# q's second half through ScalarE's queue, with a bound, a copy of v, the residual and an addition moved and four identity products out

## The chip, the cores and the metric

The kernel runs on 8 cores of one Trainium2 chip. Each core takes one of the eight batch items and does all of its work; the cores exchange nothing. The metric is the device time of one execution on the slowest core, in microseconds (us). Differences of 0.3% (0.41 us here) and less can't be told from no change.

A core has five engines with instruction rows of their own: PE (TensorE, matrix products), DVE (VectorE), ACT (ScalarE), POOL (GpSimd) and SP (SyncE, which in this kernel only issues transfers). They wait for each other by semaphores. Transfers are carried out by 16 DMA engines per core.

## The reference, cut to what matters

```
h = layernorm(x)                              # x: 8 x 1024 x 128
q, k, v = h Wq' + bq, h Wk' + bk, h Wv' + bv  # 4 heads of 32
s = clip(q k' / sqrt(32), -10, 10);  s = where(adj == 0, -10, s)   # adj: 1024 x 1024
out = softmax(s) v Wo' + bo + h               # residual
x = x + layernorm(out) * gamma + beta         # "x1" below
h = layernorm(x)                              # "x2" below
w = softmax of the two largest of h Wg + bg + bias, spread over 8 experts
y = sum over experts e of w[e] * (relu(h W1[e] + b1[e]) W2[e] + b2[e])
return x + y
```

## The kernel before, in words

**Tiling.** Rows of x stand on the 128 partitions in 8 chunks of 128, in two halves of 4 chunks (512 columns where tokens lie along the free axis). Attention runs in 16 steps i (G = 16): two query halves, and in each of them the 8 key chunks. A step makes the scores of its 128 keys against 512 queries for all four heads, in two pairs of heads.

**A step, by engine.** PE makes the scores (L522). DVE clips each pair of heads against a bound (L944): the bound is made from the adjacency mask, so that a masked score comes out as the lowest value. ACT takes the exponential of each pair (L757). Two steps later PE sums the exponentials over keys (L532) and multiplies them with v (L542); ACT turns the sum into its reciprocal by a logarithm (L764) and an exponential (L770); a step after that DVE normalises the step's context (L959), and POOL adds it to the half's context (L357). Products that need more precision than one fast pass are split into an upper and a lower part (hi and lo).

**stack_q and stack_k.** The scores use q and k with their upper and lower parts stacked on the partitions, four groups of 32 rows. The first halves are stacked by PE with copies behind it; the second halves (512 columns) are written to their place by transfers from SBUF to SBUF, four for each of q and k, 256 KB each: two from the upper part (q_hi, written by ACT, L740), two from the lower part (q_lo, written by DVE, L909). stack_q's second half is needed by the scores of step 8, the first of the second query half.

**SP's row** is the queue of nearly all transfers, in this order: x, constants, mask loads 0 to 3, half of w1, the four of stack_k, mask load 4, the other half of w1, mask load 5, the four of stack_q, mask loads 6 and 7, four pieces of w2, and at the end the output in four quarters (L321). A mask load is 512 KB and holds two key chunks, that is two steps. Loads 4 to 7 belong to the second query half: steps 8 and 9 use load 4.

**Bounds.** POOL makes those of loads 0, 1, 3, 4, 6 and 7, one key chunk at a time (L376), at set places in its row; DVE makes those of load 2 (behind step 1) and 5 (behind step 7), both chunks at once (L929).

**Between attention and experts.** When the first query half is done, PE projects its context (L554), DVE adds the residual (L964), takes its statistics (L971, L975); POOL shifts and scales in three operations (L331, L335, L339) and adds x (L347, "first_x1"); DVE takes statistics again, and writes x2 (L1003). PE transposes x2 (L563, turn_x2), ACT copies it (L778, L779), PE makes the gates, DVE chooses the experts. All of this is woven into steps 11 to 15 of the second half. Ahead of turn_x2, PE multiplies the identity with itself, four products (keep_warm, L584), twice. They write a bank that nobody reads until the next real product goes there.

**The experts**: 8 experts for each of the two halves of tokens; PE up (L650), ACT relu (L810), DVE weights (L1133), ACT and POOL or DVE split (L818, L466, L1141), PE down (L691, L694); ACT copies the result (L824) in two quarters for each half.

**The order of the work** is written out by hand: one block of code for each engine, with a loop over the steps, in which conditions on i put the extra work at its place. What stands in an engine's row is done in that order.

Of the kernel before, what the change touches and what calls it, by code (L numbers as in the profile page):

```python
# [6 lines left out]
F32 = mybir.dt.float32  # L7
# [10 lines left out]
DH = D // H  # L18
# [44 lines left out]
RELU_IN_PSUM = (*range(3, E), *range(E + 2, NQ * E))  # L63
BOUND_AT = {1: 2, 7: 5}
BOUNDS_BY_POOL = (0, 1, 3, 4, 6, 7)
# [15 lines left out]
def build(nc, t):  # L81
    ctx = ExitStack()
    with ctx:
# [126 lines left out]
        s_T, s_Te, s_proj = sem("s_xT"), sem("s_xT_copied"), sem("s_projected")  # L210
        s_hi, s_lo, s_v = sem("s_qk_upper"), sem("s_qk_lower"), sem("s_v")
        s_turned = sem("s_heads_turned")
# [42 lines left out]
        def _(sp):  # L255
# [8 lines left out]

            def stack_end(which, count, done):

                for lower, ready in enumerate((s_hi, s_lo)):
                    sp.wait_ge(ready, count)
                    for g in ((lower, lower + 2) if which else (2 * lower, 2 * lower + 1)):
                        sp.dma_start(stack[which][DH * g:DH * (g + 1), :, QC:].bitcast(F32),  # L270
                                     parts[which][lower][:, QC:].bitcast(F32)).then_inc(done, 16)

# [16 lines left out]
            load_w1(0)  # L289
            stack_end(1, 3, s_stk)  # L290
            load_adj(4)
            load_w1(1)
            load_adj(5)
            stack_end(0, 4, s_stq)
            load_adj(6)
            load_adj(7)
            for i in range(W_PIECES):
# [16 lines left out]
            for c in range(NQ):  # L314
                spread_weights(c)
            for i in range(2 * NQ):

                c, half = divmod(i, 2)
                cols = slice(QC // 2 * half, QC // 2 * (half + 1))
                sp.wait_ge(s_ye, i + 1)  # L320
                sp.dma_start(t["out"][:, QC // 2 * i:QC // 2 * (i + 1)], ysb[c][:, cols]).then_inc(s_out, 16)  # L321
# [3 lines left out]
        def _(pool):  # L325
# [111 lines left out]
            for i in range(LAG_NORM + 1, G + LAG_NORM):  # L437
                if i == 15:
                    pool.wait_ge(s_x2, 1)
                add_context(i - LAG_NORM)  # L440
                if i in W1_PARTS_AT:
                    weight_parts(W1_PARTS_AT[i])
                if i == 11:
                    add_beta()
                if i == 14:
                    pick_rows()
                if i == 12:
                    shift_and_scale(0)
                    shift_and_scale(1)
                if i == 13:  # L450
                    shift_and_scale(2)
                    first_x1()
                if i in W2_PARTS_AT:
                    weight_parts(W_PIECES + W2_PARTS_AT[i])
                if i in BOUND_BY_POOL_AT:
                    make_bound(BOUND_BY_POOL_AT[i])
                if i == 17:
                    pool.wait_ge(s_b2, 16)
                    into_parts(b2_raw[:, :], [part[:, :] for part in b2], 2 * W_PIECES)
# [17 lines left out]
        def _(pe):  # L477
# [57 lines left out]
            def context(g):  # L535
                qc, k = chunk_of(g)
                if g == 0:
                    pe.wait_ge(s_v, 2)
                if g >= 2:
                    pe.wait_ge(s_pc, g - 1)  # L540
                for h in range(H):
                    q = pe.matmul(pctx[g % 2][DH * h:DH * (h + 1), :], v[:, k, DH * h:DH * (h + 1)],  # L542
                                  probs[g % 3][:, h, :], start=True, stop=True)
# [80 lines left out]
            context(G - 2)  # L624
            keep_warm(KEEP_WARM)
            turn_x2(0)
# [99 lines left out]
        def _(act):  # L726
# [16 lines left out]
            def copy_stack(which, h):  # L743
                act.wait_ge(s_turned, turned_at(which, h))
                act.activation(stack[which][:, h, 0:QC], stack_banks[which][h], ACT.Copy).then_inc(s_stA, 1)

            def copy_v(c, bank, count):
                act.wait_ge(s_proj, count)
# [71 lines left out]
            def copy_y(c):  # L820
                act.wait_ge(s_dn, (c + 1) * E)
                for half in range(2):
                    cols = slice(QC // 2 * half, QC // 2 * (half + 1))
                    act.activation(ysb[c][:, cols], down_bank[c][:, cols], ACT.Copy).then_inc(s_ye, 1)  # L824

            def copy_x1():
# [5 lines left out]
            for i in range(G):  # L832
# [13 lines left out]
                exp(i, 1)  # L846
                if i == 1:
                    copy_v(1, pctx[0], 5)
                if i == 2:
                    upper_part(0, 1, misc, 6)  # L850
                if LAG_INV <= i < 15:
                    one_over_sums(i - LAG_INV)
# [30 lines left out]
        def _(dve):  # L883
# [30 lines left out]
            def copy_stack(which, h):  # L914
                dve.wait_ge(s_turned, turned_at(which, h))
                dve.tensor_scalar(stack[which][:, h, 0:QC], stack_banks[which][h], 1.0, None, ALU.mult)\
                    .then_inc(s_stD, 1)

            def output_bias():

# [11 lines left out]
            def clip(g, pair):  # L932

                qc, k = chunk_of(g)
                if pair == 0:
                    if g // ADJ_KT in BOUNDS_BY_POOL:
                        dve.wait_ge(s_boundp, ADJ_KT * BOUNDS_BY_POOL.index(g // ADJ_KT) + g % ADJ_KT + 1)
                    elif g % ADJ_KT == 0:
                        dve.wait_ge(s_bound, list(BOUND_AT.values()).index(g // ADJ_KT) + 1)
                if g >= 2:  # L940
# [148 lines left out]
            for i in range(G):  # L1089
                clip(i, 0)  # L1090
                if i == 0:
                    copy_stack(1, 3)
                if i == 3:
                    lower_part(0, 1, misc, 4)
                if i == G - 1:
                    stats3(0)
                clip(i, 1)
                if i == 12:
                    stats2(0)
                if i == 0:  # L1100
# [3 lines left out]
                if i in BOUND_AT:  # L1104
                    make_bound(BOUND_AT[i])
                if i == 11:
                    residual(0)
            norm3(0)
# [93 lines left out]
```

## Time and profile before

| | |
|---|---|
| time, median of 3 runs | 135.84 us (135.61 to 135.98) |
| the profiled execution's own time | 135.71 us |
| its span, first to last instruction of the slowest core (core 6) | 133.8 us |
| spans of the 8 cores | 133.1 to 133.8 us |
| mean granted TensorE clock of the cores | 0.996 to 1.000 |
| busy, share of the span | PE 92%, DVE 79%, POOL 77%, ACT 76% |
| chain that ended last, by engine | PE 38%, POOL 22%, DVE 14%, DMA 10%, issue 8%, ACT 4% |

The times of rows are microseconds from the start of the span of core 6. The share of busy time is a mean over stages that differ: loading and first projections until about 15, attention in steps until about 72, the experts until 131, the output. The chain that ended last is followed back from the last instruction, at each step to what released it, so it names the work that set the end.

### The profile page before, as it was taken

The page shows a single profiled execution, that of the slowest core. Times are in us where ns is not written, and L with a number is a line of the kernel's source. Part 1 is how long each engine was busy: PE and PEld are TensorE (multiplying, and loading weights), DVE is VectorE, ACT ScalarE, POOL GpSimd, SP SyncE. Part 2 cuts the span into 40 slices and gives each one's busy share as a digit, 9 for nine tenths or more (in the row PEclk, how much of TensorE's full clock was granted, in tenths as well). Part 3 has the DMA queues.
Part 4 walks back from the last instruction along what each step waited for, and adds up shares of the span by engine and source line. Part 5 has one row for each costly group of instructions (what it writes and reads, how often), then busy time and mean ns, then how long its engine had stood idle before and what let it go on. Part 6 is the DMA issues. An engine that isn't in the chain of part 4 may idle for free.

```text
span 133.8 us, 2139 instructions; the slowest of 8 cores (133.1 to 133.8 us)
## 1 busy us (share of the span) xinstructions
PE 123.3 (92%) x669; PEld 73.0 (55%) x669; DVE 106.0 (79%) x210; ACT 101.9 (76%) x168; POOL 103.3 (77%) x90
## 2 busy tenths in 40 slices
PE   5869979999997999998989999998999999999990
PEld 5837456323333333523334656786888667888860
DVE  1588979599999999899893857599945386989980
ACT  3138568989997999789987299199897399688821
POOL 7418999959998999999988969979969255433570
PEclk9999999999999999999999999999999999999999
DMA  4989639999999200000000002891000005940002
GB/s 127 216 205 333 200 80 135 139 354 213 145 222 386 72 0 0 0 2 5 0 0 0 0 0 31 89 306 56 2 0 0 0 10 164 225 160 0 0 0 78
DMA packets 6122, 13.23 MB, mean 99 GB/s; under 512 B 704, under 2 KB 1360, under 8 KB 6112
## 3 DMA queue, kind: packets, MB, share of 16 engines
q1 hardware_dynamic: 6112, 13.11, 40.8%
q8 instruction: 5, 0.08, 0.3%
q14 instruction: 5, 0.04, 0.1%
HBM read 10.45 MB, written 0.56 MB: 82 GB/s over the span
## 4 chain that ended last, share of the span: by engine, by line
PE 38%; POOL 22%; DVE 14%; DMA 10%; issue 8%; ACT 4%; SPq 1%; ACTq 0%; POOLq 0%; DVEq 0%
PE scores L650 12%; POOL ctxs L357 8%; DMA adj<-in_adj 7%; POOL adj L376 6%; PE pden L691 6%; PE pden L694 3%; PE pctx L691 3%; POOL w_lo L364 3%; DMA xall<-in_x 3%; DVE st L971 2%; DVE weighted L1133 2%; ACT relu L810 2%; DVE clipped L944 2%; POOL xall L416 2%; PE pctx L694 1%
## 5 line engine op out<-in xcount | busy, mean ns | idle before, releaser
L466 POOL TENSOR_TENSOR hid_lo<-weighted,hid_hi 128x512 fp32r<-128x512 f32 x23 | 29.7, 1311 | 13.6 <-ACT hid_hi L818 13.6
L944 DVE SCALAR_TENSOR_TENSOR clipped<-scores,adj 128x1024 f32<-128x1024 f32 x32 | 37.8, 1215 | 2.5 <-ACT probs L757 1.4
L757 ACT ACTIVATE probs<-clipped 128x1024 f32<-128x1024 f32 x32 | 33.6, 1052 | 4.9 <-DVE clipped L944 4.1
L376 POOL TENSOR_SCALAR adj<-adj 128x512 f32<-128x512 int32 x12 | 23.2, 1950 | 5.3 <-DVE xn L900 3.1
L522 PE MATMUL scores<-stack_q,stack_k 128*128 128x512 f32 x64 | 20.0, 425 | 2.7 <-DVE clipped L944 1.5
L357 POOL TENSOR_TENSOR ctxs<-ctxs,part_ctx 128x512 f32<-128x512 f32 x14 | 18.1, 1290 | 2.4 <-DVE part_ctx L959 1.2
L522 PEld LDWEIGHTS scores<-stack_q,stack_k 128*128 128x128 f32 x64 | 10.5, 188 | 16.7 <-DVE clipped L944 13.4
L818 ACT ACTIVATE hid_hi<-weighted 128x512 fp32r<-128x512 f32 x32 | 18.5, 637 | 0.0
L542 PE MATMUL pctx<-probs,v 128*32 128x512 f32 x128 | 16.7, 594 | 0.5 <-DVE part_ctx L959 0.5
L532 PE MATMUL pden<-probs,ones 128*32 128x512 f32 x128 | 17.0, 605 | 0.0
L810 ACT ACTIVATE scores<-scores,consts 128x512 f32<-128x512 f32 x22 | 13.7, 663 | 2.9 <-PE scores L650 2.9
L1133 DVE TENSOR_TENSOR weighted<-scores,spread 128x512 f32<-128x512 f32 x22 | 14.0, 678 | 1.6 <-DMA spread<-comb_rows_dram 1.1
L650 PE MATMUL scores<-x_hi,w_hi 128*128 128x512 f32 x32 | 13.3, 415 | 0.4 <-DVE weighted L1133 0.4
L650 PE MATMUL scores<-x_lo,w_hi 128*128 128x512 f32 x32 | 12.5, 391 | 0.0
L650 PE MATMUL scores<-x_hi,w_lo 128*128 128x512 f32 x32 | 12.5, 391 | 0.0
L1141 DVE TENSOR_TENSOR hid_lo<-weighted,hid_hi 128x512 fp32r<-128x512 f32 x9 | 10.6, 1181 | 0.7 <-ACT hid_hi L818 0.7
L364 POOL TENSOR_TENSOR w_lo<-w_raw,w_hi 128x512 fp32r<-128x512 f32 x8 | 10.3, 1289 | 0.7
L770 ACT ACTIVATE rden<-lnden 128x512 f32<-128x512 f32 x16 | 9.9, 622 | 0.1
L542 PEld LDWEIGHTS pctx<-probs,v 128*32 128x32 f32 x128 | 3.9, 110 | 10.4 <-issue 7.8
L959 DVE TENSOR_TENSOR part_ctx<-pctx,rden 128x512 f32<-128x512 f32 x14 | 9.5, 679 | 0.0
L764 ACT ACTIVATE lnden<-pden 128x512 f32<-128x512 f32 x16 | 9.3, 583 | 0.0
L584 PE MATMUL misc<-ident 128*128 128x128 f32 x42 | 7.0, 332 | 1.6 <-POOL ident L391 1.6
(165 smaller groups left out, 204.3 us busy)
## 6 DMA issues: line engine op xcount, KB each, us to landing
adj<-in_adj SPq DMA_DIRECT2D x8, 512.0 KB, 11.6
spread<-comb_rows_dram SPq DMA_DIRECT2D x12, 256.0 KB, 6.4
w_raw<-in_w SPq DMA_DIRECT2D x2, 512.0 KB, 10.8
w_raw<-in_w SPq DMA_DIRECT2D x4, 256.0 KB, 10.3
xall<-in_x SPq DMA_DIRECT2D x2, 256.0 KB, 3.4
stack_k<-k_hi SPq DMA_DIRECT2D x2, 256.0 KB, 4.9
stack_k<-k_lo SPq DMA_DIRECT2D x2, 256.0 KB, 7.2
stack_q<-q_hi SPq DMA_DIRECT2D x2, 256.0 KB, 9.1
```

The lines of the kernel that those rows point to most:

```text
L357: pool.tensor_tensor(ctxs[qc][:, :], ctxs[qc][:, :], part_ctx[g % 2][:, :], ALU.add).then_inc(s_add, 1)
L376: pool.tensor_scalar(bound[:, qc, k, :], adj[:, qc, k, :], 0, HALF, ALU.is_equal, ALU.subtract)\
L466: pool.tensor_tensor(hid[n % HIDS][1][:, k, :], act_m[n % HIDS][:, k, :], hid[n % HIDS][0][:, k, :].bitcast(F32), ALU.subtract).then_inc(( ...
L522: q = pe.matmul(sc[pair][:, i, :], stack[1][:, h, P * k:P * (k + 1)], stack[0][:, h, QC * qc:QC * (qc + 1)], start=True, stop=True)
L532: q = pe.matmul(pden[DH * h:DH * (h + 1), :], ones[:, :], probs[g % 3][:, h, :], start=True, stop=True)
L542: q = pe.matmul(pctx[g % 2][DH * h:DH * (h + 1), :], v[:, k, DH * h:DH * (h + 1)], probs[g % 3][:, h, :], start=True, stop=True)
L650: q = pe.matmul(sc[n % 2][:, k, :], w[:, e, cols], x[:, :], start=(at == 0), stop=(at == 2))
L757: act.activation(probs[g % 3][:, heads, :], clipped[g % 2][:, heads, :], ACT.Exp, scale=-CLIP / HALF)\
L810: act.activation(relu_of(n, k), sc[n % 2][:, k, :], ACT.Relu, bias=b1[:, e * HC + k:e * HC + k + 1]).then_inc(s_relu, 1)
L818: act.activation(hid[n % HIDS][0][:, k, :], act_m[n % HIDS][:, k, :], ACT.Copy).then_inc(s_hh, 1)
L944: dve.scalar_tensor_tensor(out=clipped[g % 2][:, heads, :], in0=sc[pair][:, :, :], scalar=HALF, in1=bound[:, qc, k, :].unsqueeze(1).to_bro ...
L1133: dve.tensor_tensor(act_m[n % HIDS][:, k, :], relu_of(n, k), weight, ALU.mult)\
```

## The change

Line numbers of the code after are a few higher than those of before. In the diff "..." stands where lines are left out.

```diff
-BOUND_AT = {1: 2, 7: 5}
+BOUND_AT = {7: 5}
+FIRST_BOUND = 2
...
@ SP's row
             load_adj(4)
             load_w1(1)
             load_adj(5)
-            stack_end(0, 4, s_stq)
             load_adj(6)
+            sp.wait_ge(s_stq, STACK_LOADS * 16)
             load_adj(7)
...
-            for i in range(2 * NQ):
+            for i in range(2 * NQ - 1):
...
@ POOL's row
-                add_context(i - LAG_NORM)
+                if i != 13:
+                    add_context(i - LAG_NORM)
...
                 if i == 13:
                     shift_and_scale(2)
                     first_x1()
+                    add_context(i - LAG_NORM)
@ PE's row
                 if g == 0:
-                    pe.wait_ge(s_v, 2)
+                    pe.wait_ge(s_v, 1)
                 if g >= 2:
                     pe.wait_ge(s_pc, g - 1)
+                elif g == 0:
+                    pe.wait_ge(s_vd, 1)
...
             context(G - 2)
-            keep_warm(KEEP_WARM)
             turn_x2(0)
@ ACT's row
+            def stack_q_end(lower):
+                act.wait_ge((s_hi, s_lo)[lower], 4)
+                for g in (2 * lower, 2 * lower + 1):
+                    act.dma_start(stack[0][DH * g:DH * (g + 1), :, QC:].bitcast(F32),
+                                  parts[0][lower][:, QC:].bitcast(F32)).then_inc(s_stq, 16)
...
+                    if c == NQ - 1 and half == 1:
+                        act.wait_ge(s_ye, 2 * NQ)
+                        act.dma_start(t["out"][:, QC * c + QC // 2:QC * (c + 1)], ysb[c][:, cols]).then_inc(s_out, 16)
...
                 exp(i, 1)
-                if i == 1:
-                    copy_v(1, pctx[0], 5)
                 if i == 2:
                     upper_part(0, 1, misc, 6)
+                    stack_q_end(0)
+                if i == 3:
+                    stack_q_end(1)
@ DVE's row
                 clip(i, 0)
                 if i == 0:
                     copy_stack(1, 3)
+                    make_bound(FIRST_BOUND)
+                if i == 2:
+                    copy_v(1, pctx[0], 5)
...
                 clip(i, 1)
                 if i == 12:
+                    residual(0)
                     stats2(0)
...
-                if i == 11:
-                    residual(0)
```

What it does, part by part:

1. The four transfers of stack_q's second half are issued by ACT instead of SP: the two of q_hi behind its writing at step 2, the two of q_lo behind the second exponential of step 3. SP issues mask load 6 directly behind load 5, and waits for all four of stack_q ahead of load 7.
2. DVE makes the bound of load 2 in step 0, between its last stack copy and the second clip, instead of behind step 1.
3. The second copy of v is DVE's (step 2, between the clips) instead of ACT's (step 1).
4. The residual of the first half is added behind both clips of step 12 instead of ahead of them.
5. POOL's addition of step 10's context stands behind first_x1 instead of ahead of the third shift-and-scale operation.
6. The four identity products between the context of step 14 and turn_x2 are gone.
7. ACT issues the last quarter of the output itself, behind its copy.

How the rows of instructions read, first ACT's around steps 1 to 3, before and after. "DMA" is an issue; q_hi is the upper part of q's second half.

```order
L757 ACTIVATE probs<-clipped 128x1024
L749 ACTIVATE v<-pctx 128x512
L757 ACTIVATE probs<-clipped 128x1024
L764 ACTIVATE lnden<-pden 128x512
L757 ACTIVATE probs<-clipped 128x1024
L740 ACTIVATE q_hi<-misc,consts 128x512
L770 ACTIVATE rden<-lnden 128x512
```

```order
L768 ACTIVATE probs<-clipped 128x1024 x2
L775 ACTIVATE lnden<-pden 128x512
L768 ACTIVATE probs<-clipped 128x1024
L744 ACTIVATE q_hi<-misc,consts 128x512
L755 DMA stack_q<-q_hi 32x4x512 x2
L781 ACTIVATE rden<-lnden 128x512
L768 ACTIVATE probs<-clipped 128x1024
L775 ACTIVATE lnden<-pden 128x512
L768 ACTIVATE probs<-clipped 128x1024
L755 DMA stack_q<-q_lo 32x4x512 x2
L781 ACTIVATE rden<-lnden 128x512
```

The copy of v is out of ACT's row, and four issues are in, two ahead of the reciprocal of step 0, two ahead of that of step 1.

SP's row in the same part of the program, before and after (adj is a mask load, w_raw a piece of w1 or w2):

```order
L270 DMA stack_k<-k_lo 32x4x512 x2
L263 DMA adj<-in_adj 128x1024
L275 DMA w_raw<-in_w 128x1024
L263 DMA adj<-in_adj 128x1024
L270 DMA stack_q<-q_hi 32x4x512 x2
L270 DMA stack_q<-q_lo 32x4x512 x2
L263 DMA adj<-in_adj 128x1024 x2
```

```order
L271 DMA stack_k<-k_lo 32x4x512 x2
L264 DMA adj<-in_adj 128x1024
L276 DMA w_raw<-in_w 128x1024
L264 DMA adj<-in_adj 128x1024 x3
L281 DMA w_raw<-in_w 128x512 x4
```

Mask loads 5, 6 and 7 now follow each other; the wait for stack_q, which this listing doesn't show, stands ahead of the last of them.

DVE's row at steps 11 and 12, before and after (res is the residual's sum):

```order
L959 TENSOR_TENSOR ctxs<-pctx,rden 128x512
L964 TENSOR_TENSOR res<-misc,xn 128x512
L944 SCALAR_TENSOR_TENSOR clipped<-scores,adj 128x1024 x2
L971 BN_STATS st<-res 128x6 x4
L975 BN_AGGR mv<-st 128x2 x4
```

```order
L979 TENSOR_TENSOR ctxs<-pctx,rden 128x512
L964 SCALAR_TENSOR_TENSOR clipped<-scores,adj 128x1024 x2
L984 TENSOR_TENSOR res<-misc,xn 128x512
L991 BN_STATS st<-res 128x6 x4
L995 BN_AGGR mv<-st 128x2 x4
```

The residual has changed places with step 12's two clips.

## Rows read from the trace of the kernel before

**Rows 1.** Chain of waits: start us, us, what.
```profile
20.68 9.60 DMA adj<-in_adj
...
70.84 1.09 PE misc L584 x8
```

**Rows 2.** Timeline, POOL: start, us, line, op, tiles, count, idle before.
```profile
30.35 3.81 POOL L376 TENSOR_SCALAR adj<-adj 128x512 f32<-128x512 int32 x2 [1.79 <-DMA adj<-in_adj]
...
42.31 1.92 POOL L376 TENSOR_SCALAR adj<-adj 128x512 f32<-128x512 int32 x1 [0.45 <-DMA adj<-in_adj]
...
50.51 2.74 POOL L357 TENSOR_TENSOR ctxs<-ctxs,part_ctx 128x512 f32<-128x512 f32 x2
```

**Rows 3.** Timeline, PE, scores of steps 8 and 12.
```profile
41.41 1.15 PE L522 MATMUL scores<-stack_q,stack_k 128*128 128x512 f32 x4 [0.83 <-DMA stack_q<-q_lo]
...
54.27 1.18 PE L522 MATMUL scores<-stack_q,stack_k 128*128 128x512 f32 x4
```

**Rows 4.** Timeline, DVE, residual to x2 of the first half.
```profile
54.56 0.69 DVE L964 TENSOR_TENSOR res<-misc,xn 128x512 f32<-128x512 f32 x1 [0.46 <-PE misc L554]
55.16 2.34 DVE L944 SCALAR_TENSOR_TENSOR clipped<-scores,adj 128x1024 f32<-128x1024 f32 x2
...
66.73 0.87 DVE L971 BATCH_NORM_STATS2 st<-xall 128x6 f32<-128x128 f32 x4 [0.53 <-POOL xall L347]
...
69.63 1.11 DVE L1003 TENSOR_SCALAR x<-xall,mv,rstd 128x128 f32<-128x128 f32 x4
```

**Rows 5.** Stretches: us, busy of PE, PEld, DVE, ACT, POOL; clock, DMA share, GB/s.
```profile
20.00:28.00 8.00, 8.00 (x54) 3.55 (x53) 6.57 (x8) 7.22 (x10) 7.83 (x8) 1.00 1.06 155
28.00:30.30 2.30, 2.08 (x16) 0.88 (x16) 2.30 (x3) 2.06 (x4) 0.56 (x1) 1.00 1.03 415
30.30:41.30 11.00, 10.28 (x76) 3.40 (x64) 10.90 (x13) 10.85 (x16) 10.78 (x9) 1.00 1.06 206
...
41.40:55.10 13.70, 13.67 (x92) 5.90 (x92) 13.21 (x14) 12.78 (x18) 13.11 (x10) 1.00 0.21 79
55.10:70.80 15.70, 14.70 (x103) 4.82 (x101) 15.11 (x34) 13.57 (x22) 14.44 (x12) 1.00 0.01 2
```

**Rows 6.** Line 270, its issues in ns, and from issue to landing.
```profile
L270 SPq DMA_DIRECT2D stack_q<-q_hi x2: 559/970/1382, 26.5 to 27.1; - x2
L270 SPq DMA_DIRECT2D stack_q<-q_lo x2: 610/614/617, 28.6 to 29.2; - x2
...
DMA to landing us min/median/max: 8.5/9.9/12.0
...
L270 SPq DMA_DIRECT2D stack_k<-k_lo x2: 547/574/602, 19.4 to 20.0; - x2
...
DMA to landing us min/median/max: 6.6/7.2/7.8
```

**Rows 7.** Timeline, ACT, steps 2 and 3, and the copy of x2.
```profile
25.83 0.68 ACT L740 ACTIVATE q_hi<-misc,consts 128x512 fp32r<-128x512 f32 x1
...
27.23 1.06 ACT L757 ACTIVATE probs<-clipped 128x1024 f32<-128x1024 f32 x1 [0.19 <-DVE clipped L944]
...
72.40 0.60 ACT L778 ACTIVATE x2s<-misc 128x512 f32<-128x512 f32 x1 [0.78 <-PE misc L563]
```

**Rows 8.** Timeline, DVE, steps 0 to 3 and ahead of step 8.
```profile
15.97 0.68 DVE L916 TENSOR_SCALAR stack_k<-pden 128x512 fp32r<-128x512 f32 x1
17.54 1.23 DVE L944 SCALAR_TENSOR_TENSOR clipped<-scores,adj 128x1024 f32<-128x1024 f32 x1 [0.88 <-PE scores L522]
...
21.60 0.68 DVE L929 TENSOR_SCALAR adj<-adj 128x1024 f32<-128x1024 int32 x1
...
25.97 1.22 DVE L944 SCALAR_TENSOR_TENSOR clipped<-scores,adj 128x1024 f32<-128x1024 f32 x1 [1.43 <-ACT probs L757]
...
41.26 1.15 DVE L929 TENSOR_SCALAR adj<-adj 128x1024 f32<-128x1024 int32 x1
```

**Rows 9.** Timeline, ACT, the last copy of the output.
```profile
130.66 0.66 ACT L824 ACTIVATE lnden<-pden 128x256 f32<-128x256 f32 x2 [2.65 <-PE pden L694]
```

**Rows 10.** Line 321, the last two issues of the output, in ns.
```profile
L321 SPq DMA_DIRECT2D out_dram<-lnden x2: 332/382/432, 131.1 to 131.4; - x2
```

More of the change, by code:

```diff
@@ L210, in build @@
         s_T, s_Te, s_proj = sem("s_xT"), sem("s_xT_copied"), sem("s_projected")
-        s_hi, s_lo, s_v = sem("s_qk_upper"), sem("s_qk_lower"), sem("s_v")
+        s_hi, s_lo, s_v, s_vd = sem("s_qk_upper"), sem("s_qk_lower"), sem("s_v"), sem("s_v_by_dve")
         s_turned = sem("s_heads_turned")
@@ L263, in load_adj, with stack_k_end @@
                 sp.dma_start(adj[:, qc, k:k + ADJ_KT, :], t["adj"][:, qc, k:k + ADJ_KT, :]).then_inc(s_adj[i], 16)
-            def stack_end(which, count, done):
+            def stack_k_end():
                 for lower, ready in enumerate((s_hi, s_lo)):
[L268 to L271, printed above, removed]
+                    sp.wait_ge(ready, 3)
+                    for g in (lower, lower + 2):
+                        sp.dma_start(stack[1][DH * g:DH * (g + 1), :, QC:].bitcast(F32),
+                                     parts[1][lower][:, QC:].bitcast(F32)).then_inc(s_stk, 16)
             def load_w1(i):
@@ L289, in _ @@
             load_w1(0)
-            stack_end(1, 3, s_stk)
+            stack_k_end()
             load_adj(4)
@@ L917, in copy_stack, with copy_v @@
                     .then_inc(s_stD, 1)
+            def copy_v(c, bank, count):
+                dve.wait_ge(s_proj, count)
+                dve.tensor_scalar(v[:, TC * c:TC * (c + 1), :].rearrange("p n d -> p (n d)"), bank[:, :], 1.0, None, ALU.mult)\
+                    .then_inc(s_vd, 1)
             def output_bias():
@@ L938, in clip @@
                     elif g % ADJ_KT == 0:
-                        dve.wait_ge(s_bound, list(BOUND_AT.values()).index(g // ADJ_KT) + 1)
+                        dve.wait_ge(s_bound, (FIRST_BOUND, *BOUND_AT.values()).index(g // ADJ_KT) + 1)
                 if g >= 2:
```

## The prediction

> **What bounds the kernel now.** I read the chain of waits first. It leaves the load phase through one mask transfer: the fifth load (key chunks 0 and 1 of the second query half) takes 9.60 us to land at 30.28 [rows 1]. GpSimd waits 1.79 for it, makes two bounds from it, and from then on its row of work has one hole, 0.45 at 42.31, until its additions for the first half end at 53.25 (50.51 + 2.74) [rows 2]. TensorE's output projection needs those additions and stands ahead of step 12's scores, which start at 54.27 [rows 3]; VectorE waits 0.46 for that projection at 54.56 and clips step 12 from 55.16 [rows 4]. So a later fifth load, beyond what GpSimd's hole takes up, reaches the end.
>
> Second, the table of stretches: in the attention loop no engine is clearly the limit. From 41.4 to 55.1 TensorE is busy 13.67 of 13.70 us, VectorE 13.21; from 55.1 to 70.8 VectorE is busy 15.11 of 15.70 [rows 5], and 0.53 of the missing 0.59 is one wait, at 66.73, for GpSimd's first_x1 [rows 4]. What is put on VectorE there costs its length.
>
> Third, the transfers. From 20 us on the DMA engines are busy all the time (share 1.03 to 1.06), but move 155 GB/s while the stack_k copies run, 415 while only masks run, and 206 while masks and stack_q share the time [rows 5]. The stack copies, SBUF to SBUF, are what occupies the engines. stack_q's last copy is issued at 29.2 and lands 12.0 later, at 41.2, and TensorE's scores of step 8, from 41.41, waited 0.83 for it [rows 3, 6].
>
> **The change part by part**, summed on the profiled execution (135.71 us: 133.8 of span and 1.9 around it; it is 0.13 below the median of 135.84).
>
> *Identity products out.* They run from 70.84 for 1.09 us [rows 1], between context(14) and the transposes of x2. x2 is ready at 69.63 + 1.11 = 70.74 [rows 4], so the transposes can start at 70.84. Then ScalarE's copy of x2 comes up from 72.40 to where ScalarE is free, 0.78 earlier, since its wait for these transposes is 0.78 [rows 7]. This copy leads to the gates and the expert choice. TensorE stands idle no longer than before, and its clock is granted at 1.00 in this stretch [rows 5], so I see no price. **-0.78.**
>
> *Residual moved, addition moved.* The residual is 0.69 long and holds VectorE from 54.56 to 55.16, 0.60 [rows 4]. Where it stood, VectorE was waiting for the projection in any case, and step 12's first clip would not come much earlier without it: its two matmuls from 54.27 take half of 1.18 [rows 3] and about 0.15 until they are seen, 55.0. In its new place behind clip(12,1) it is followed by stats2, a normalise and further clips with no hole: +0.61. With add_context(10) behind first_x1, first_x1 comes one addition (1.3 us) earlier on GpSimd and the 0.53 wait at 66.73 [rows 4] goes; +0.61 later, VectorE arrives there when it is done. What is late next is VectorE itself. The moved addition is only needed by the last steps' ring of buffers. Sum **+0.1**, bounds -0.5 (the residual's cost falls into a hole) to +0.6 (the wait stays).
>
> *q's four transfers on ScalarE's queue: the mask.* Before, SP's row ran fifth mask load, w1, sixth load, stack_q; the fifth had only stack_k's last copy ahead of it. That copy is issued at 20.0 and lands 7.8 later, 27.8 to 27.9 [rows 6]; the fifth load follows at 30.28, 2.4 later. Now ScalarE issues q_hi's two copies when q_hi is made (25.83 + 0.68 = 26.51 [rows 7]), before the mask has started to move, on a queue of their own. SP had issued the same copies at 26.5 and 27.1 [rows 6], but behind the masks. So they share the engines with the mask from about 28 on. Bounds: 0 late, if the copies only start once the mask is through, as they did on one queue; +2.4, if each gets half the engines and the 2.4 doubles. I take 1.0, the lower side of the middle: part of the load moves before the first copy's packets come. GpSimd's hole of 0.45 goes, since the seventh load no longer waits behind stack_q, and clip(12) has 0.1 to give, now that the residual is gone from ahead of it (55.16 against 55.0-55.1). 1.0 - 0.55 = **+0.45**, bounds 0 to +1.85.
>
> *The same transfers: stack_q.* It no longer waits behind w1 and the sixth load, so the 0.83 wait may go. By itself this is worth nothing: VectorE was at a normalise and then at bound 5 from 41.26 for 1.15 us until it clips step 8 [rows 8]. **0**, if all four are there by 41.4; a loss only if they are later (rival 4).
>
> *The same transfers: ScalarE's time.* The four issues took SP 0.56, 1.38, 0.61 and 0.62 us [rows 6]; three of four are near 0.6. The first pair waits until q_hi is written, so it lies bare: 1.2. The second lies beside exp(3,1), which is 1.06 long: 0.2 bare. ScalarE gives back 0.7 with the copy of v and 0.19 of idle time ahead of the next exp [rows 7]. Left is about 0.5 on the sums and contexts of TensorE behind it, and the 0.83 at step 8 hides it. **0**, bounds 0 to +1.2 (priced below as a rival).
>
> *Bound 2 and the copy of v.* The bound takes 0.68 at 21.60; at its new place VectorE stands 0.88 in a wait (until 17.54), and the third load must be there [rows 8]; SP's row has two more large loads between it and stack_k's copies. The copy of v on VectorE costs what its copy of the stack costs, 0.68, and the 1.43 that VectorE waits ahead of 25.97 covers it [rows 8]. The bound's time saved at 21.60 ends in the same wait. **0** each, bounds -0.1 to +0.3.
>
> *Last out quarter.* ScalarE's copy ends at 130.66 + 0.66 = 131.32 [rows 9]; SP issued this transfer only at 131.4, behind the one before it, in 0.33 to 0.43 [rows 10]. **-0.1**, bounds -0.2 to +0.2 (ScalarE's issue is longer than SP's).
>
> Sum: -0.78 + 0.10 + 0.45 - 0.10 = -0.33. On the median: 135.84 - 0.33 = **135.5 us**.
>
> **A rule against the change.** The trace has all of these transfers on one queue, with the engines full from 20 to 41.3 [rows 5], so it doesn't show two queues together. The Trainium skill, "DMA: Bandwidth & Descriptors", section "Issuing engines are not separate DMA queues", says that transfers started by different engines run on the same 16 DMA engines and interleave, so that starting them elsewhere saves only the time of the issue. By that rule stack_q gains nothing and the sum has rival 4 in place of my 0; the full engines in the rows agree with it. The same page, section "Queues, rings and completion order", says that an engine takes turns between the queues at packet granularity; by that the mask does share with the copies, and the sum has my +0.45 or rival 2, not rival 1.
>
> **The rivals.**
> 1. *The mask isn't late beyond GpSimd's 0.55.* For it: most of the 2.4 us could lie before the first packet of a copy issued at 26.5 and 27.1. Against: the copies were issued before the mask started. Then -0.78 + 0.10 - 0.10 = -0.78: **135.1**.
> 2. *Slower: the fifth mask load is held behind ScalarE's copies by 2 us or more.* One path: mask, bounds 8 and 9 on GpSimd, its additions, the projection, step 12. At 2.4: -0.78 + 1.85 = +1.07: **136.9**. It decides from 0.55 + 0.78 = 1.33 us of lateness. For it: 155 against 415 GB/s [rows 5], so every stretch given to copies costs masks dearly. Against: the mask is the older transfer.
> 3. *ScalarE is held by its issues.* If each pair costs 0.56 + 1.38 as q_hi's pair did [rows 6], that is 0.74 more a pair, 1.48, less 0.33 left of the cover at step 8: +1.15 in place of or on top of the mask's 0.45: 136.2 to 136.7, taken **136.4**. Against: three of four issues took 0.6.
> 4. *The change doesn't do what it says: stack_q lands no earlier.* The engines have the same bytes to move between 28 and 42, and now the seventh mask load stands ahead of SP's wait, and takes its share. All four by 42.0 to 42.1 instead of 41.4 makes step 8's scores and the first clip 0.7 later, in place of the mask's 0.45 rather than beside it: -0.78 + 0.7 = -0.08: **135.8**.
>
> **How the numbers follow.** Forecast 0.37, rival 1 0.22, rival 2 0.18, rival 3 0.09, rival 4 0.14. The forecast's own range is 135.1 to 136.0 (mask 0.55 to 1.5 late). The range 134.8 to 136.7 takes in rivals 1 and 4, 0.15 below rival 1 and a little more, and most of rival 3; it leaves out most of rival 2 and a faster tail, together about 0.2. A measurement of this kernel tells 0.3% (0.41 us) from no change: under 135.43 is faster, over 136.25 slower. Faster: 0.15 of the forecast and 0.21 of rival 1, 0.36. Slower: 0.02 of the forecast, 0.16 of rival 2, 0.07 of rival 3, 0.02 of rival 4, 0.27 and, for what no case names, 0.02 more. The rest, 0.35, is the same.
>
> **What would show it.** GpSimd's first bound of the fifth load at 31.4 (30.35 + 1.0) bears out the mask's term; by 30.9 it is rival 1, past 31.7 the change is slower. Step 8's scores without a wait for stack_q: the forecast; with a wait until 42, rival 4. ScalarE's 1/sum behind q_hi at 27.7: the forecast; past 28.4, rival 3. VectorE's stats3 without its 0.53 wait, the projection's wait without the residual behind it, and no 0.78 ahead of ScalarE's copy of x2 show the middle; the copy of x2 stands at 71.62 + 0.45 + 0.1 = 72.2 (before 72.40). The prediction is wrong if the transfers land in another order than named, or if a wait that I left at nothing (ScalarE for the statistics, TensorE for v) opens.

## The result, and the profile after

The kernel after takes 137.10 us (136.86 to 137.34, 4 runs) against 135.88 for the kernel before: ratio 1.0096, 95% interval 1.0082 to 1.0110, slower by 1.2 to 1.3 us. The forecast was 135.5, the range ended at 136.7. Run again among the experiments it took 137.01 (ratio 1.0091).

The profiled execution after took 136.94 us; the span of its slowest core, 7, is 135.1 (the others from 133.8). This core is 0.18 later than core 6 of before at the first clip (15.01 against 14.83), which has to be taken off when rows are compared one by one.

Rows of the timelines of the kernel after, core 7, in order of time (start, us, engine, line, operation, tiles, shape, count, idle before and what ended it; ACTq are ScalarE's DMA issues; "..." where rows are left out):

```profile
26.76 1.91 ACTq L755 DMA_DIRECT2D stack_q<-q_hi  x2
28.72 0.63 ACT L781 ACTIVATE rden<-lnden 128x512 f32<-128x512 f32 x1 [1.99 <-issue]
...
30.55 3.81 POOL L377 TENSOR_SCALAR adj<-adj 128x512 f32<-128x512 int32 x2 [2.35 <-DMA adj<-in_adj]
...
42.27 1.15 PE L525 MATMUL scores<-stack_q,stack_k 128*128 128x512 f32 x4 [0.49 <-DMA stack_q<-q_lo]
...
55.93 2.36 DVE L964 SCALAR_TENSOR_TENSOR clipped<-scores,adj 128x1024 f32<-128x1024 f32 x2 [0.95 <-PE scores L525]
58.20 0.68 DVE L984 TENSOR_TENSOR res<-misc,xn 128x512 f32<-128x512 f32 x1
58.92 0.87 DVE L991 BATCH_NORM_STATS2 st<-res 128x6 f32<-128x128 f32 x4
...
60.86 1.28 POOL L358 TENSOR_TENSOR ctxs<-ctxs,part_ctx 128x512 f32<-128x512 f32 x1 [1.25 <-DVE part_ctx L979]
...
67.63 0.86 DVE L991 BATCH_NORM_STATS2 st<-xall 128x6 f32<-128x128 f32 x4
...
69.61 1.89 POOL L386 TENSOR_TENSOR pick<-ident 16x1024 fp32r<-16x1024 f32 x1
...
70.53 1.82 DVE L1023 TENSOR_SCALAR x<-xall,mv,rstd 128x128 f32<-128x128 f32 x4
...
72.43 1.27 POOL L358 TENSOR_TENSOR ctxs<-ctxs,part_ctx 128x512 f32<-128x512 f32 x1 [0.94 <-DVE x L1023]
...
73.10 0.60 ACT L789 ACTIVATE x2s<-misc 128x512 f32<-128x512 f32 x1 [0.49 <-PE misc L568]
...
77.56 1.28 POOL L365 TENSOR_TENSOR w_lo<-w_raw,w_hi 128x512 fp32r<-128x512 f32 x1
...
78.06 0.82 DVE L1076 TENSOR_SCALAR comb<-comb 128x32 fp32r<-128x32 f32 x1
...
79.80 1.27 POOL L358 TENSOR_TENSOR ctxs<-ctxs,part_ctx 128x512 f32<-128x512 f32 x1 [0.95 <-DVE part_ctx L979]
...
85.05 3.75 POOL L469 TENSOR_TENSOR hid_lo<-weighted,hid_hi 128x512 fp32r<-128x512 f32 x3
```

And the rows of before, core 6, that answer to the later ones and don't stand ahead of the prediction:

```profile
57.43 0.86 DVE L971 BATCH_NORM_STATS2 st<-res 128x6 f32<-128x128 f32 x4
...
67.89 1.88 POOL L385 TENSOR_TENSOR pick<-ident 16x1024 fp32r<-16x1024 f32 x1
...
75.95 1.28 POOL L364 TENSOR_TENSOR w_lo<-w_raw,w_hi 128x512 fp32r<-128x512 f32 x1
...
77.36 0.18 DVE L1056 TENSOR_SCALAR comb<-comb 128x32 fp32r<-128x32 f32 x1
...
78.45 1.28 POOL L357 TENSOR_TENSOR ctxs<-ctxs,part_ctx 128x512 f32<-128x512 f32 x1 [1.23 <-DVE part_ctx L959]
...
83.71 2.50 POOL L466 TENSOR_TENSOR hid_lo<-weighted,hid_hi 128x512 fp32r<-128x512 f32 x2
```

Read from top to bottom, after less before, the 0.18 still in it:

- The fifth mask load isn't late: GpSimd's first bound 30.55 against 30.35 [rows 2].
- Step 8's scores are: 42.27 against 41.41 [rows 3], +0.86. ScalarE's issues hold its 1/sum of step 0 back to 28.72, and stack_q lands later as well (TensorE, though late itself, still waits 0.49). It stays so to step 12: 55.93 against 55.16 [rows 4], +0.77.
- Behind the residual's new place it is 1.5 (statistics at 58.92 against 57.43). The wait ahead of stats3 is gone, as forecast: 67.63 against 66.73 [rows 4], +0.90.
- x2 starts 0.90 late and ends 1.61 late, since its four instructions take 1.82 instead of 1.11 [rows 4]. GpSimd's row selector ("pick", the 0/1 rows by which TensorE spreads the combine weights) runs beside them until 71.50; before, it was over at 69.77, when x2 had just begun.
- The products are out and the copy of x2 comes at 73.10, only 0.70 late [rows 7]: 0.91 is won back.
- The rounding copy of the combine weights takes 0.82 instead of 0.18, beside GpSimd's split of w2, which before was over 0.13 ahead of it. So 0.64 of that 0.91 is lost.
- GpSimd's first lower part of an expert's hidden layer (hid_lo) starts at 85.05 against 83.71, +1.34; about that is left at the end. Between x2 and hid_lo GpSimd's row has one hole, 0.95 against 1.23: its wait for the normalise that stands behind the combine weights in VectorE's row.

The chain of waits of the kernel after (start, us, what) leaves the load phase through ScalarE's queue and stack_q, no longer through the mask and GpSimd [rows 1]:

```profile
27.43 1.24 ACTq L755
...
29.22 0.56 ACTq L755
29.80 12.33 DMA stack_q<-q_lo
```

### The profile page after: what moved, and what is told of

Same layout as the page of the kernel before. It is cut to its first block, busy times and chain, and to the rows that moved or that the text cites. A ratio compares the mean times of both kernels' runs of the same rounds, so it can differ in the third digit from the quotient of the medians.

```text
span 135.1 us, 2124 instructions; the slowest of 8 cores (133.8 to 135.1 us)
## 1 busy us (share of the span) xinstructions
PE 123.7 (92%) x661; PEld 73.5 (54%) x661; DVE 107.3 (79%) x211; ACT 101.4 (75%) x167; POOL 103.3 (76%) x90
## 4 chain that ended last, share of the span: by engine, by line
PE 55%; DVE 20%; DMA 9%; issue 6%; ACT 5%; ACTq 2%; POOL 0%; DVEq 0%; POOLq 0%
PE scores L654 12%; DMA stack_q<-q_lo 9%; PE scores L525 6%; PE pden L695 6%; DVE clipped L964 5%; PE pden L535 4%; PE misc L589 4%; PE pctx L547 3%; PE pden L698 3%; PE pctx L695 3%; DVE st L991 3%; DVE weighted L1155 2%; ACTq L755 2%; DVE part_ctx L979 1%; PE pctx L698 1%
## 5 line engine op out<-in xcount | busy, mean ns | idle before, releaser
L547 PEld LDWEIGHTS pctx<-probs,v 128*32 128x32 f32 x128 | 3.9, 109 | 10.4 <-issue 7.9
```

## The experiments

The first four were made to part three prices: the transfers, the residual's place, and VectorE held while GpSimd works.

**The transfers back in SP's row.** `-sp.wait_ge(s_stq, ...)` ahead of load 7, `+stack_q_end()` behind load 5 in SP's row, both issues out of ScalarE's.

> The kernel after with q's four transfers back in SP's row (behind mask load 5, ahead of load 6); all else as after. Theory (three prices: transfers on a second queue land later; the residual behind step 12's clips; VectorE's scalar-operand instructions held while GpSimd works): step 8's scores back from 42.27 to about 41.4, ScalarE's 1/sum of step 0 back from 28.72 to about 26.5, all behind it 0.6 to 0.7 earlier, the two stalls (x2 1.8, the combine weights' 0.82) unchanged: 136.4. Rival A (the transfers and ScalarE's issues are the whole loss): 135.5 or less. Rival B (the transfers are hidden, the loss is elsewhere): 137.1.

Measured 136.38, ratio 1.0052 (1.0034 to 1.0070): 0.6 to 0.7 less than after. Step 8 is on time, the stalls stay (x2 1.85, combine weights 0.83). Neither rival fits.

**The residual back.** `-residual(0)` behind `clip(12, 1)`, `+if i == 11: residual(0)`.

> The kernel after with the residual back ahead of step 12's clips, behind step 11. Theory: VectorE loses 0.7 between its second clip of step 12 and the statistics behind it, normalise, steps 13 to 15 and x2 start 0.7 earlier, GpSimd with them since its addition waits for that normalise; 136.4. Rival A (the residual's place costs nothing, as only the late scores count): 137.1.

Measured 136.30, ratio 1.0040 (1.0024 to 1.0055). stats3 still doesn't wait, since the addition stays behind first_x1; x2 is still held (1.87). The residual's place is worth what it takes.

**GpSimd's selector earlier.** `-if i == 14: pick_rows()`, `+if i == 12: pick_rows()` ahead of the addition.

> The kernel after with GpSimd's row selector (1.88 us, which ran beside x2's four instructions) made three steps earlier, in the 1.25 us in which GpSimd waits for step 9's normalise. Theory (VectorE's tensor-scalar instructions are held while GpSimd runs one of its own): x2's four take 1.1 instead of 1.8, the rest 0.7 earlier: 136.4. Rival C (x2 is long for another reason, its place among other engines' work): x2 stays at 1.8, 137.1 or a little more, since the selector's 0.6 beyond the wait is then in front of the first addition.

Measured 136.27, ratio 1.0031 (1.0011 to 1.0051). Its timeline:

```profile
59.38 1.89 POOL L386 TENSOR_TENSOR pick<-ident 16x1024 fp32r<-16x1024 f32 x1
...
70.34 1.10 DVE L1023 TENSOR_SCALAR x<-xall,mv,rstd 128x128 f32<-128x128 f32 x4
```

With GpSimd at rest x2 takes 1.10: it was held by the instruction beside it.

**Only the products out of the kernel before.** `-keep_warm(KEEP_WARM)` ahead of `turn_x2(0)`.

> The kernel before with only the four identity products out. By the prediction's step: -0.78, 135.1. Theory: the copy of x2 and the gates come 0.8 earlier, but the expert choice's last tensor-scalar then meets GpSimd's split of w2, which in the kernel before had ended 0.13 ahead of it; it takes 0.82 instead of 0.18 and gives 0.64 back: -0.15 to -0.3, 135.6 to 135.7. Rival D (the products keep something warm): 135.9 or more.

Measured 135.65, ratio 0.9986 (0.9972 to 1.0000): 0.1 to 0.2 for a step that the forecast put at 0.78. Its timeline:

```profile
76.20 1.29 POOL L364 TENSOR_TENSOR w_lo<-w_raw,w_hi 128x512 fp32r<-128x512 f32 x1
...
76.70 0.83 DVE L1055 TENSOR_SCALAR comb<-comb 128x32 fp32r<-128x32 f32 x1
...
83.70 2.50 POOL L466 TENSOR_TENSOR hid_lo<-weighted,hid_hi 128x512 fp32r<-128x512 f32 x2
```

The rounding copy comes earlier, meets the split and ends with it; and GpSimd's first lower hidden part is where it was, 83.70. Rival D falls as well: TensorE's granted clock is 1.00 in every stretch from 66 to 90 us, with the products and without. Then I tried to free the two held steps by their form.

**Products out, and the rounding in another form.** As above, and `-dve.tensor_scalar(comb2.., comb, 1.0, ..)`, `+dve.tensor_tensor(comb2.., kept, 1/sum.., ALU.mult)`.

> The kernel before with the four identity products out, and the rounding copy of the combine weights (the tensor-scalar that took 0.83 in the run with the products out alone) written as a tensor-tensor product of the same two factors. Theory: a tensor-tensor instruction of VectorE isn't held by GpSimd's; it takes 0.2 beside the same GpSimd work, and the products give their whole 0.7 to 0.8: 135.0. Rival F (what is held is this place in the row, whatever the form): 135.65 as without it.

Measured 135.51, ratio 0.9983 (0.9972 to 0.9994): no 0.6 gained. Its timeline:

```profile
75.52 1.29 POOL L364 TENSOR_TENSOR w_lo<-w_raw,w_hi 128x512 fp32r<-128x512 f32 x1
...
76.03 0.19 DVE L1055 TENSOR_TENSOR comb<-misc,top 128x32 fp32r<-128x32 f32 x1
76.25 0.60 DVE L1057 TENSOR_TENSOR comb<-comb 128x32 f32<-128x32 f32 x1
```

The rewritten step isn't held (0.19), but the next one is (0.60, where the kernel before has 0.19), up to the end of the split, 76.81. The one that passes takes an input from "misc", a PSUM bank; the one that is held reads only SBUF.

**Both forms in the kernel after.** The same, and x2 as scalar-tensor-tensor with 1/deviation as the second tensor.

> The kernel after, everything at its place, with the two held tensor-scalar steps in other forms: x2 as scalar-tensor-tensor, the combine weights' rounding as tensor-tensor. Theory: x2's four take 1.1 beside GpSimd's selector, the rounding 0.2 beside the split of w2: -0.7 and -0.6, 135.8. Rival F (place, not form): 137.1.

Measured 136.51, ratio 1.0062 (1.0045 to 1.0079). Its timeline:

```profile
69.34 1.88 POOL L386 TENSOR_TENSOR pick<-ident 16x1024 fp32r<-16x1024 f32 x1
...
70.23 1.94 DVE L1023 SCALAR_TENSOR_TENSOR x<-xall,mv,rstd 128x128 f32<-128x128 f32 x4
```

My theory of the form falls: x2, SBUF only in either form, is held as before. The time fell more than the trace accounts for (the combine weights end 0.1 to 0.2 earlier in relation to x2's start); why is not shown. The kernel before, measured again beside each group of runs, has medians from 135.71 to 135.88, so 0.2 of it can be chance.

**Mask load 6 held behind stack_q.** `-load_adj(6)` ahead of the wait, `+load_adj(6)` behind it.

> The kernel after with SP's wait for stack_q ahead of mask load 6 instead of load 7, so that only w1 and load 5 share the engines with stack_q. Theory (the shared engines and their bytes make stack_q late): its last copy lands by 41.0 instead of 42.1, step 8's scores start at 41.8, when TensorE is there, without a wait; load 6 then lands at 43.5 or later and GpSimd waits 1.5 for it, which cancels the gain: 137.0 to 137.6. Rival G (ScalarE's queue is slow by itself): stack_q at 42.1 as before, 137.1 to 138.

Its runs scatter from 138.23 to 141.29, so only its trace is used. The issues of q_lo in ns and the landing of all four, then its timeline:

```profile
L755 ACTq DMA_DIRECT2D stack_q<-q_lo x2: 555/580/605, 28.9 to 29.5; - x2
...
DMA to landing us min/median/max: 8.5/9.6/10.4
```

```profile
41.22 1.20 PE L525 MATMUL scores<-stack_q,stack_k 128*128 128x512 f32 x4
...
46.08 1.92 POOL L377 TENSOR_SCALAR adj<-adj 128x512 f32<-128x512 int32 x1 [4.52 <-DMA adj<-in_adj]
```

stack_q lands by 29.5 + 10.4 = 39.9 instead of 42.1 (29.80 + 12.33): the load beside it was what made it late. The price is larger than I expected: GpSimd waits 4.5 for load 6. TensorE now waits for nothing at step 8. From the first clip to step 8's scores the medians over the eight cores differ by 26.24 before, 26.96 after, 26.54 here: by these, ScalarE's issues make 0.3 of the 0.7 and the shared engines 0.4. The shares are rough, since in its profiled execution the cores of before fall into two groups: four wait for stack_q and take 26.5 to 26.6, four don't and take 25.7 to 25.8. Here all eight take 26.5 to 26.6, in the kernel after 26.7 to 27.3.

**The parts that gained, together.** The kernel after with the edits of the first, second and both form experiments.

> The parts that gained, put together: the kernel after with q's transfers back in SP's row, the residual back ahead of step 12, and both held steps in the other forms. From 136.4 (transfers back): -0.7 for the residual, -0.7 for x2, -0.6 for the combine weights: 134.3 if the parts add; 134.8 or more if another wait (first_x1 ahead of its statistics, ScalarE's reciprocal ahead of the copy of x2) takes some of it.

Measured 135.46, ratio 0.9986 (0.9969 to 1.0004), not 134.3: the gains don't add. x2 starts 1.1 earlier than before but is held for 2.00 and ends 0.1 to 0.3 earlier, and that is all that the time shows. This asked for a new theory: what counts is when x2 ends. Behind x2, GpSimd's row takes 12.4 to 12.9 us from its first addition to the first lower hidden part in each kernel so far. Up to the end of the second split of w2 it has no hole; there the combine weights, if they come early, are held, and the one hole behind it (0.73 to 1.23) is GpSimd's wait for the normalise that follows them. So the weights can't be ready before that split ends, and its end hangs on x2. The next two test this by making that row shorter.

**ScalarE takes two of GpSimd's instructions.** `+act.activation(w2's upper part, w_raw, ACT.Copy)` twice behind the copy of x2; GpSimd does only the lower part of these two pieces.

> The kernel before, products kept, with ScalarE writing the upper parts of w2's last two pieces in the 2.6 us in which it waits for the expert choice, so that GpSimd's row behind x2 is two instructions (1.2 us) shorter. Theory H: what sets the end behind x2 is GpSimd's row, which runs nearly without a hole from the end of x2 to the hidden parts of the first experts; its first hidden part starts at 82.5 instead of 83.7 and the time falls by 0.7 to 1.2: 134.7 to 135.1. Rival K: the chain through the copy of x2, gates and combine weights sets it, as the prediction had it, and GpSimd's row is slack: 135.8.

Measured 135.28, ratio 0.9968 (0.9956 to 0.9981): -0.4, half of what I expected. GpSimd is 0.8 earlier at its first hidden part, but from there to the second half's combine weights it is 0.45 longer (table). GpSimd's last addition and, on TensorE, the projection of the second half's context that needs it, before and here:

```profile
82.46 1.29 POOL L357 TENSOR_TENSOR ctxs<-ctxs,part_ctx 128x512 f32<-128x512 f32 x1
...
83.89 1.13 PE L554 MATMUL pden<-consts,ctxs 128*128 128x128 f32 x8
```

```profile
81.65 1.28 POOL L358 TENSOR_TENSOR ctxs<-ctxs,part_ctx 128x512 f32<-128x512 f32 x1
...
83.61 1.05 PE L561 MATMUL pden<-consts,ctxs 128*128 128x128 f32 x8
```

Before, the projection follows the addition by 0.14 (83.75 to 83.89), here by 0.68 (82.93 to 83.61): now TensorE's expert scores ahead of it, which wait for the combine weights, come last. So the split takes away GpSimd's part of the wait, and the path that the prediction followed sets the end.

**The same, and the products out.**

> As e9, and the four identity products out as well. Theory H: with GpSimd's row shorter the combine weights' path counts again, and the products, which gave 0.1 to 0.2 alone, give 0.3 to 0.8 here: 134.0 to 134.6. Rival K: they add nothing to e9 (their gain is lost somewhere else than in GpSimd's row).

Measured 134.77, ratio 0.9920 (0.9907 to 0.9932). Its timeline:

```profile
75.00 1.29 POOL L373 TENSOR_TENSOR w_lo<-w_raw,w_hi 128x512 fp32r<-128x512 f32 x1
...
81.84 5.01 POOL L473 TENSOR_TENSOR hid_lo<-weighted,hid_hi 128x512 fp32r<-128x512 f32 x4
```

The same edit that gave 0.1 to 0.2 alone gives 0.5 to 0.65 beside the shorter row. In GpSimd's row itself, from its first addition behind x2 to the first lower hidden part, it is more: 12.89 us before and 12.63 without the products, 12.17 with the split and 11.27 with both (medians over the cores, which agree to 0.04), so 0.26 alone and 0.90 here. This is the fastest kernel of the study, 0.8% faster than before.

**The transfers alone, in the kernel before.**

> The kernel before with only the change of q's four transfers (issued by ScalarE, mask load 6 ahead of the wait). Theory: ScalarE's 1/sum of step 0 at 28.4 or later, stack_q landing at 42 instead of 41.2, step 8's scores 0.6 later and everything to x2 with them: 136.4. Rival B (hidden): 135.8. The forecast's own step (mask 1.0 late, stack_q hidden) would be 136.3 too, but with the first bound of the fifth load at 31.4 and step 8 on time.

Measured 136.28, ratio 1.0045 (1.0030 to 1.0061). On its slowest core TensorE doesn't wait for stack_q at all; ScalarE makes it late, as this row shows. On four other cores it does wait for stack_q, 0.39 to 0.57.

```profile
28.55 0.63 ACT L777 ACTIVATE rden<-lnden 128x512 f32<-128x512 f32 x1 [1.35 <-issue]
```

**The kernel after with the transfers and the residual back and ScalarE's split.**

> The kernel after with q's transfers back in SP's row, the residual back ahead of step 12, and ScalarE writing the upper parts of w2's last two pieces. Theory H: x2 ends 0.1 to 0.3 earlier than before (the addition's gain less GpSimd's hold), GpSimd's row behind it is 1.2 shorter, the combine weights come 0.9 earlier and no longer beside a split: 134.0 to 134.5. Rival K: 135.5, as with the other forms.

Measured 134.79, ratio 0.9930 (0.9916 to 0.9943): no better than the products and the split alone. x2 is held again (1.94), so moving the addition gains nothing here.

**Residual and addition alone, in the kernel before.** Parts 4 and 5 of the change.

> The kernel before with only the residual behind step 12's clips and the addition of step 10 behind first_x1. The prediction's step: stats3's 0.53 wait pays for the residual's 0.61, +0.1: 135.8. Theory: so it does up to x2's start (+0.1 to +0.2), but GpSimd, whose addition of step 9 waits for the normalise behind the residual, reaches the selector later, the selector runs beside x2, and x2's four take 1.8: x2 ends 0.8 to 0.9 later and the time is 136.5.

Measured 136.32, ratio 1.0042 (1.0027 to 1.0056). Its timeline:

```profile
68.87 1.88 POOL L385 TENSOR_TENSOR pick<-ident 16x1024 fp32r<-16x1024 f32 x1
...
69.76 1.85 DVE L1005 TENSOR_SCALAR x<-xall,mv,rstd 128x128 f32<-128x128 f32 x4
```

As the theory had it: x2 starts 0.1 later and ends 0.9 later on the slowest core (medians over the cores: 0.0 and 0.7).

**ScalarE's split in the kernel after, and the kernel after again.**

> The kernel after with ScalarE writing the upper parts of w2's last two pieces (as e9 and e10). Theory H: behind x2 it gains as much as e10 did over the kernel with the products out alone, 0.9: 136.2 where e15 gives 137.1; it stays slower than before by what x2's end is late. Rival: the loss of the change is passed on elsewhere, and it gains less than 0.4.

> The kernel after once more, beside e13 and e14: 137.0 to 137.2 (+1.1 to +1.3 over before).

Measured 135.81, ratio 1.0003 (0.9984 to 1.0023), and 137.01, ratio 1.0091 (1.0064 to 1.0118). The split gains 1.2 here and 0.4 in the kernel before. With it in both, the change costs 0.5 (135.81 against 135.28) instead of 1.2: the 0.7 between is about what taking the products out gives beside the split. The 0.5 that stays goes with x2's late end, 71.75 against 70.27.

All in one table: medians over the eight cores of each profiled execution, from the rows of the first clip, of x2, of GpSimd's first hid_lo and of the second half's combine weights; ratio to before. The first clip shows how far executions differ before the change acts; what it differs by has to be taken off.

| kernel | first clip | x2 ends | first hid_lo | from there to second combine weights | ratio |
|---|---|---|---|---|---|
| before | 14.59 | 70.36 | 83.33 | 21.26 | 1 |
| after | 14.57 | 71.69 | 84.41 | 21.28 | 1.0096 |
| products out | 14.68 | 70.33 | 83.05 | 21.27 | 0.9986 |
| transfers alone | 14.42 | 70.77 | 83.73 | 21.24 | 1.0045 |
| residual and addition | 14.54 | 71.09 | 83.78 | 21.28 | 1.0042 |
| split by ScalarE | 14.54 | 70.27 | 82.52 | 21.71 | 0.9968 |
| split, products out | 14.37 | 70.03 | 81.37 | 21.73 | 0.9920 |
| after, split | 14.50 | 71.75 | 83.09 | 21.72 | 1.0003 |

## Why the prediction was wrong

**Identity products, -0.78: the step that failed.** That ScalarE's copy of x2 would come 0.8 earlier was right: without the products alone it starts 0.78 behind x2's end instead of 1.66. That the end would follow was not. I followed the chain of waits of before through the products [rows 1] and didn't ask what else ran from x2's end to the experts. GpSimd did, without a hole up to the end of its second split of w2 at 77.23. VectorE's rounding copy of the combine weights, at 77.36, had only 0.13 to come forward before it met this split and was held to its end. So a second path lay close behind the one I followed: the combine weights are done 6.77 behind x2's end instead of 7.03, 0.26 earlier, and the time fell by 0.1 to 0.2. With GpSimd's row shortened, 0.90 of its row and 0.5 to 0.65 of the time came of the same edit. The 2 by 2 of the runs (neither, each, both) shows this; why the time shows less than the row does is open. In the whole change the products had less left to give: with the residual and the addition moved, x2 ends so late that ScalarE copies it 0.91 behind its end with the products still in, and 0.75 behind it in the kernel after.

**Residual and addition, +0.1: mis-sized.** Measured alone +0.42%, 0.6 us. The wait ahead of stats3 paid for the residual, as the step said. What it missed is that GpSimd's addition of step 9 now waits for a normalise behind the residual (1.25), that the selector slides beside x2, and that x2 is then held. The prediction read GpSimd's row only for what it delivers, not for what its instructions do to VectorE's. A row of before hinted at it: bound 5 took 1.15 against 0.68 for bound 2 [rows 8], and I priced nothing on it. Bound 5 started beside one of GpSimd's additions, as the first of these rows of before shows; in the kernel after (the other two) it runs beside one of GpSimd's bounds:

```profile
40.57 1.29 POOL L357 TENSOR_TENSOR ctxs<-ctxs,part_ctx 128x512 f32<-128x512 f32 x1
```

```profile
42.03 1.92 POOL L377 TENSOR_SCALAR adj<-adj 128x512 f32<-128x512 int32 x1
...
42.47 0.72 DVE L949 TENSOR_SCALAR adj<-adj 128x1024 f32<-128x1024 int32 x1
```

The Trainium skill, "SBUF — State Buffer", section "SBUF: two separate sides", has the rule: VectorE and GpSimd share a pair of ports under an exclusive lock, which a VectorE instruction in a two-port mode, or with two SBUF inputs against a GpSimd instruction that reads SBUF, has to take, and whoever comes second waits for the other's whole instruction. The trace agrees where GpSimd's instruction is a tensor-tensor: the four of x2 end 0.85 after the selector (72.35 and 71.50), the held copies end with the split, an instruction with an input from PSUM passes in 0.19, and both forms of x2 are held. Where GpSimd's instruction is a tensor-scalar it agrees only in part: bound 5 takes 0.72 beside one, and bound 2, which has one beside it in both kernels, 0.68. In the 192 such pairs of all the traces VectorE's bound took 0.68 or 0.69 whenever it started 0.48 to 1.29 into GpSimd's, and up to 1.15 when it started earlier or later in it. So a tensor-scalar of GpSimd doesn't hold VectorE for the whole of its 1.92, and there the measurement decides.

**stack_q, 0: mis-sized, +0.6 with ScalarE's time.** Transfers alone gave +0.45%, 0.6 us. Rivals 3 and 4 were both right in part: the q_hi pair took 1.9 on ScalarE's queue, as it had on SP's, and stack_q landed at 42.1, not before 41.4. The sum had 0 for each, on the ground that the 0.83 wait at step 8 and VectorE's own work would hide them; together they came out at 0.7 at step 8, and VectorE's work hid next to nothing of it (its first clip of step 8 is at 43.11 against 42.33, 0.6 later without the 0.18). The wait itself was there on four cores of before only. The Trainium skill's rule that the prediction set against the change ("DMA: Bandwidth & Descriptors", "Issuing engines are not separate DMA queues") agrees with the runs: with load 6 beside them the copies land at 42.1, without it by 39.9, and nothing came of another queue.

**The mask, +0.45: didn't happen.** The fifth load landed when it had; the copies took nothing from it. Rival 1's condition held, and rival 2 fell. That this term was wrong the other way made the miss smaller, which was luck. The turns between queues that the prediction cited from the Trainium skill ("DMA: Bandwidth & Descriptors", "Queues, rings and completion order") beside this term would have made the load late; 30.55 against 30.35 doesn't show it.

**Bound 2 and the copy of v (0) and the last quarter (-0.1)** weren't run alone. Bound 2 took 0.68 at its new place, and the rows show no loss from either: the first experiment has both moves and takes 26.1 to 26.3 from the first clip to step 8's scores, the run with the residual and the addition alone, which has neither, the same 26.1 to 26.3. The last quarter is borne out: from the end of ScalarE's last copy to the end of the span it is 2.50 to 2.55 in the seven kernels in which SP issues it, and 2.34 to 2.46 in the ten in which ScalarE does (medians over the cores).

The three parts measured alone, 0.61 + 0.57 - 0.19 (their ratios times 135.8), make +1.0 of the +1.2. The rest is no more than the intervals of these ratios.

## What to carry to other kernels

A chain of waits shows one path; before a step on it is counted as gain, look for an engine whose row is full beside it and joins it later, and shorten that row in one run to see which of the two sets the end. When an instruction moves on one engine, ask also which instructions of other engines now run at the same time: here 0.7 and 0.6 us came from nothing but two steps of GpSimd that had been over just before, and no longer were. A second queue didn't make the copies land earlier here, where the DMA engines were full, and the engine that issued them paid for it with 1.9 us of its row.

## What the runs showed of the hardware

- VectorE's tensor-scalar, tensor-tensor and scalar-tensor-tensor instructions that read only SBUF were held by a running tensor-tensor of GpSimd up to its end: x2's four 1.82 to 2.00 instead of 1.10, a 0.18 copy 0.83. A reciprocal with one SBUF input took its 0.18 beside the split. Beside a tensor-scalar of GpSimd (a bound, 1.92) VectorE's bound took its 0.68 when it started 0.48 to 1.29 into it, while GpSimd's became up to 2.44 long, and it was held, up to 1.15, when it started earlier or later. I had not expected that a scalar-tensor-tensor would be held like a tensor-scalar.
- Of two copies issued one after the other the second took 1.24 us on ScalarE's queue and 1.38 on SP's [rows 6], at the same point of the program; with the transfers alone in the kernel before, ScalarE's pair took 1.27 on two cores and 1.55 to 2.01 on the other six. Why the second is sometimes long stays open.
- In the kernel after the DMA engines were no longer full while stack_q was on its way: 155 GB/s at a share of 0.82 where the kernel before had 206 at 1.06 [rows 5]. SP's queue holds less there, since mask load 7 waits for stack_q and is issued at 42.15. So this doesn't tell what a second queue by itself does to the rate.

```profile
30.50:42.20 11.70, 10.86 (x76) 3.77 (x76) 11.04 (x12) 11.70 (x17) 11.48 (x10) 1.00 0.82 155
```
